# First layer's experts: results scattered plainly into two buffers and added on chip

## The diff under test

- The adding scatters into X become plain scatters, into one of two new HBM buffers: Y1 for m = 0, Y2 for m = 1. Both are in the tokens' order, with spare rows behind. GpSimd's waits for the stores of x and for the first half's adds are gone; at the end it waits for both halves (`laid`).
- The eight stores of x in the middle of the stage are taken out of SP's queue. The loads of the sorted rows that stood behind them move up.
- When all scatters of a half have landed, SP loads the buffer's 4096 rows back in four pieces of 512 KB: Y1 into the room of `rows`, Y2 into that of `xT`.
- VectorE adds a piece (128 partitions by 1024 elements) to x on chip: the four of Y1 behind the blocks 66, 69, 72 and 75 of the loop, the four of Y2 after the loop. Before the loop it waits for the last `residual`.
- SP then stores the four groups of x to X, 512 KB each, and waits for them.

```diff
@@ -4200,6 +4200,7 @@
     CHUNKS = NB * len(SH)
     WR, CUT = 768, 384
     ALL = 2 * BLOCKS
+    BACK = [ALL - 12 + 3 * g for g in range(GROUPS)]
     with Stage(nc, name) as st:
         ident = st.sb("ident", [128, 128])
         tri = st.sb("tri", [128, 128])
@@ -4282,7 +4283,9 @@
         residual = st.sem("residual")
         x_stored = st.sem("x_stored")
         scattered = [st.pool_dma_sem(16 * AT) for m in range(2)]
-        added = st.pool_dma_sem(16 * ALL)
+        laid = [st.pool_dma_sem(16 * BLOCKS) for m in range(2)]
+        y_in = [[st.sem(f"y_in{m}_{g}") for g in range(GROUPS)] for m in range(2)]
+        summed = st.sem("summed")
         xs_in = [st.sem(f"xs_in{n}") for n in range(len(LOTS))]
         xi_done = st.sem("xi_done")
         first_laid = st.sem("first_laid")
@@ -4298,6 +4301,8 @@
         R8, STEP, JOTA, PCOL, TID = PARTS
         lot_of = [n for n, (a, z) in enumerate(LOTS) for j in range(a, z)]
         XS = [S["XS"], S["XS2"]]
+        YS = [S["Y1"], S["Y2"]]
+        came = [rows[:, :, 0:D], xT[:].rearrange("p b (k c) -> p (b k) c", c=D)]
 
         def batch(b):
             return slice(b * TILES, (b + 1) * TILES)
@@ -4323,10 +4328,6 @@
                 for m in range(2):
                     sp.dma_start(XS[m], W["XS_fill"]).then_inc(filled, 16)
                 sp.dma_start(wall[:], W["L0_wg"].rearrange("(e p) c -> p e c", p=128)).then_inc(w_in, 16)
-                out = X.rearrange("(b k p) c -> b p k c", k=TILES, p=128)
-                for b in range(NB):
-                    sp.wait_ge(residual, b + 1)
-                    sp.dma_start(out[b], x[:, batch(b)]).then_inc(x_stored, 16)
                 for m in range(2):
                     scattered[m].wait(sp, 16 * AT)
                     for n, (a, z) in enumerate(LOTS):
@@ -4335,6 +4336,17 @@
                             sp.wait_ge(xi_done, n + 1)
                         sp.dma_start(xs[:, a:z], XS[m][a * 128:z * 128].rearrange("(j p) c -> p j c", p=128)
                                      ).then_inc(xs_in[n], 16)
+                for m in range(2):
+                    laid[m].wait(sp, 16 * BLOCKS)
+                    if m == 0:
+                        sp.wait_ge(residual, NB)
+                    back = YS[m][0:N].rearrange("(g k p) c -> g p k c", k=GT, p=128)
+                    for g in range(GROUPS):
+                        sp.dma_start(came[m][:, g * GT:(g + 1) * GT], back[g]).then_inc(y_in[m][g], 16)
+                for g in range(GROUPS):
+                    sp.wait_ge(summed, GROUPS + g + 1)
+                    sp.dma_start(tiles[g], x[:, g * GT:(g + 1) * GT]).then_inc(x_stored, 16)
+                sp.wait_ge(x_stored, 16 * GROUPS)
 
             @block.gpsimd
             def _(pool):
@@ -4354,15 +4366,14 @@
                     for k in range(AT):
                         pool.indirect_dma_start(out=XS[m], out_offset=bass.IndirectOffsetOnAxis(ap=sloti[:, m, k:k + 1], axis=0),
                                                 in_=rows[:, k], in_offset=None).then_inc(scattered[m].sem, 16)
-                pool.wait_ge(x_stored, 16 * NB)
                 for j in range(ALL):
-                    if j == BLOCKS:
-                        added.wait(pool, 16 * BLOCKS)
+                    m = j // BLOCKS
                     pool.wait_ge(xi_done, lots_before(j) + 1)
                     pool.wait_ge(y_done, j + 1)
-                    pool.indirect_dma_start(out=full, out_offset=bass.IndirectOffsetOnAxis(ap=xi[:, j:j + 1], axis=0),
-                                            in_=ys[:, j], in_offset=None, compute_op=ALU.add).then_inc(added.sem, 16)
-                added.wait(pool, 16 * ALL)
+                    pool.indirect_dma_start(out=YS[m], out_offset=bass.IndirectOffsetOnAxis(ap=xi[:, j:j + 1], axis=0),
+                                            in_=ys[:, j], in_offset=None).then_inc(laid[m].sem, 16)
+                for m in range(2):
+                    laid[m].wait(pool, 16 * BLOCKS)
 
             @block.tensor
             def _(pe):
@@ -4650,8 +4661,17 @@
                         v.tensor_copy(wg[:, j % 4, CUT:WR], wall[:, bass.ds(e, 1), CUT:WR].rearrange("p o c -> p (o c)")
                                       ).then_inc(second_laid, 1)
 
+                def add_back(m, g):
+
+                    r = slice(g * GT, (g + 1) * GT)
+                    v.wait_ge(y_in[m][g], 16)
+                    if m == 1:
+                        v.wait_ge(summed, g + 1)
+                    v.tensor_tensor(x[:, r], x[:, r], came[m][:, r], ALU.add).then_inc(summed, 1)
+
                 v.wait_ge(which_done, 2)
                 v.wait_ge(w_in, 16)
+                v.wait_ge(residual, NB)
                 lay(0)
                 lay(1)
                 for j in range(ALL):
@@ -4666,6 +4686,10 @@
                         v.wait_ge(down_done, j - 1)
                     v.tensor_tensor(h[:, j % 2], su[:, j % 2], psH[j % 2][:, 256:512], ALU.mult).then_inc(h_done, 1)
                     lay(j + 2)
+                    if j in BACK:
+                        add_back(0, BACK.index(j))
+                for g in range(GROUPS):
+                    add_back(1, g)
 
 
 def name_of(kind, what):
@@ -4748,6 +4772,8 @@
         "XW": nc.dram_tensor("XW", [N + CAP, ROWX], F32).ap(),
         "SLOT": nc.dram_tensor("SLOT", [EX, CAP], F32).ap(),
         "PX": nc.dram_tensor("PX", [128, 512], F32).ap(),
+        "Y1": nc.dram_tensor("Y1", [N + SORTED, D], F32).ap(),
+        "Y2": nc.dram_tensor("Y2", [N + SORTED, D], F32).ap(),
         "PT": nc.dram_tensor("PT", [2, 128, 128], F32).ap(),
         "XNT": nc.dram_tensor("XNT", [D, N], F32).ap(),
         "XN": nc.dram_tensor("XN", [N, D], F32).ap(),
```

## What the kernel has to compute

```python
x = x + 0.5 * _L0_ffn_ref(_layernorm(x, axis=-1), L0_ffn_gate_w, ...)

logits = x_flat @ gate_w.T
scores = jax.nn.softmax(logits, axis=-1)
_, topk_ids = jax.lax.top_k(scores, NUM_EXPERTS_PER_TOK)       # 2 of 8
w = scores * in_topk
h = jax.nn.silu(g) * u                                         # per expert
out = jnp.einsum('neh,ne->nh', expert_out, w)
out = out + shared_weight * shared                             # shared expert with its own gate
```

## The kernel as it stood

| | us |
|---|---|
| median of 3 runs | 5144.22 |
| lowest, highest | 5108.32, 5184.21 |
| the profiled execution, its own time | 5157.45 |
| its span | 5155.8 |

### Its profile

One profiled execution on the slowest core, in us unless ns is written; L12 is line 12 of the kernel. 1 busy time (PEld: TensorE's weight loads), 2 busy tenths in 40 slices (PEclk: granted clock), 3 DMA queues, 4 the chain that ended last, 5 costly groups with the idle time before them and its releaser, 6 DMA issues. The chain is left out here.

```text
span 5155.8 us, 79006 instructions
## 1 busy us (share of the span) xinstructions
PE 3643.1 (71%) x27027; PEld 2286.8 (44%) x27066; DVE 2488.5 (48%) x6272; ACT 1679.0 (33%) x3293; POOL 1786.9 (35%) x2260
## 2 busy tenths in 40 slices
PE   7917999999793868299987686554535572888755
PEld 4904656666582655134433464353235350222234
DVE  4523535555542565254444374433343813777671
ACT  1702434444262212054443121132104110655411
POOL 4852222221285434443332253552026151211114
PEclk9956869999896986599998797567657655999865
DMA  4536868888443012222221003232033342111124
GB/s 144 82 73 203 242 178 242 254 250 247 144 95 46 5 47 67 51 59 71 52 67 38 27 11 99 37 103 66 0 104 62 93 96 81 55 62 60 61 81 95
DMA packets 475991, 496.52 MB, mean 96 GB/s; under 512 B 46038, under 2 KB 435740, under 8 KB 473340
## 3 DMA queue, kind: packets, MB, share of 16 engines
q1 hardware_dynamic: 389340, 418.23, 27.6%
q0 software_dynamic: 82816, 67.11, 8.3%
q10 hardware_dynamic: 3456, 6.29, 0.3%
HBM read 289.78 MB, written 226.90 MB: 100 GB/s over the span
## 5 line engine op out<-in xcount | busy, mean ns | idle before, releaser
L3593 DVE CUSTOM_DVE_ANT_0 a_t<-a_psR,a_pos 128x512 f32<-128x512 f32 x512 | 332.2, 686 | 191.7 <-PE a_psR L3371 66.2
L3486 ACT ACTIVATE a_pT<-a_psR 128x1024 f32<-128x1024 f32 x256 | 262.0, 1024 | 471.9 <-PE a_psR L3400 471.9
L1704 DVE TENSOR_REDUCE a_mx<-a_psR 128x2 f32<-128x1024 f32 x256 | 300.9, 1218 | 97.7 <-PE a_psR L1543 86.5
L1635 ACT ACTIVATE a_pT<-a_psR 128x1024 f32<-128x1024 f32 x256 | 260.9, 1024 | 218.5 <-PE a_psR L1561 215.1
L3394 PE MATMUL a_psR<-a_ident,a_t 128*128 128x128 f32 x2048 | 315.6, 303 | 8.2 <-ACT a_pT L3486 6.6
L3394 PEld LDWEIGHTS a_psR<-a_ident,a_t 128*128 128x128 f32 x2048 | 248.2, 154 | 96.2 <-issue 52.7
L3828 POOL DMA_INDIRECT X<-m_ys,m_xi x156 | 247.1, 1584 | 73.8 <-issue 45.8
L4363 POOL DMA_INDIRECT X<-m_ys,m_xi x156 | 245.9, 1576 | 55.8 <-issue 45.0
L3286 POOL CAST a_mz<-a_mx 128x8 bf16<-128x8 f32 x64 | 13.9, 218 | 698.0 <-DVE a_mx L3593 631.1
L3602 DVE COPY a_rp<-a_psR 128x766 f32<-128x766 f32 (+1 forms) x128 | 113.7, 888 | 252.4 <-PE a_psR L3355 243.5
L1230 DVE TENSOR_REDUCE a_mx<-a_psR 128x1 f32<-128x512 f32 (+1 forms) x256 | 147.3, 617 | 173.0 <-PE a_psR L1012 172.5
(11 more groups left out here) (558 smaller groups left out, 9231.2 us busy)
## 6 DMA issues: line engine op xcount, KB each, us to landing
PR<-a_rp SPq DMA_DIRECT2D x96, 766.0 KB, 5.7
a_pos<-PR SPq DMA_DIRECT2D x64, 768.0 KB, 6.8
a_pos<-PR SPq DMA_DIRECT2D x64, 512.0 KB, 6.4
XS<-in_XS_fill_dram SPq DMA_DIRECT2D x8, 2574.0 KB, 12.6
m_xs<-XS SPq DMA_DIRECT2D x32, 528.0 KB, 5.4
a_spreadi<-INV SPq DMA_DIRECT2D x32, 512.0 KB, 7.4
PR<-a_rp SPq DMA_DIRECT2D x32, 510.0 KB, 5.1
r_wgu<-in_L_wgu_dram SPq DMA_DIRECT2D x64, 192.0 KB, 2.4
```

What stands on the lines that cost most here:

```text
L1635: a_.activation(pT[:, n % PTB, 2 * pair:2 * pair + 2], psR[x % RING][:], ACT.Exp).then_inc(exp_done, 1)
L1704: v.tensor_reduce(mx[:, u // 4 % 2, u % 4, 2 * pair:2 * pair + 2], psR[x % RING][:], AX.X, ALU.max, negate=True).then_inc(max_done, 1)
L3486: a_.activation(pT[:, n % PTB, 2 * pair:2 * pair + 2], psR[ring["T", n, pair] % RING][:], ACT.Exp).then_inc(exp_done, 1)
L3593: v.tensor_tensor_reduce(out=t[:, n % 4, g], in0=psR[ring["S", n, pair] % RING][:, e], in1=pos[:, it, g], scale=1.0, scalar=-3e38, op0=ALU ...
```

## Expected

GpSimd's issue of adding scatters was taken to bound the stage. Savings of 39.4 and 40.2 us in its two passes, 79.6 together, off a median of 5144.2 gave 5064.6, rounded to 5065 us; range 5020 to 5112.

## Measured

| | before | after |
|---|---|---|
| median, us (20 runs each) | 5157.85 | 5079.65 |
| lowest to highest | 5108.32 to 5223.24 | 5025.56 to 5189.69 |
| profiled execution | 5157.45 | 5104.25 |
| its two passes of the stage | 294.98, 293.79 | 259.87, 259.20 |

A forecast was written before the change was run, and what follows sets the result against it.

The forecast's parts named there:

- What bounds, and the scatters' price: Stage's end: GpSimd's issue rate sets it; plain scatters come 1.276 us apart, adding ones 1.934.
- The data are there at 246.4 ... neither alone decides: Loop's end: GpSimd could start its last scatter at 246.4, just when the last result is there.
- The new wait on `residual` costs nothing: Before the loop: VectorE made those sums itself, so waiting for them adds 0 us.
- 8.2 us earlier for both passes: Loop: with xs loaded earlier, the last result starts at 246.0 instead of 254.21, counted in each pass.
- Adds in the loop: Four Y1 adds behind blocks 66 to 75 cost 0.4 us each, 1.6 in all, bounds 0 and 3.6.
- The tail: After Y2's scatters land: loads, adds and stores that nothing covers take 16 us, bounds 13 and 22.
- rival 3: Tail: loads of freshly scattered rows and stores obstruct each other, 32 us instead of 16, total 5097 us; chance 0.14.
- The drain: Stage's end: GpSimd's queue drain of 5.28 us starts 16 us before the last store, so it is covered.
- Sum: 20.9 us after the last result, loop 8.2 earlier: 39.4 and 40.2 saved in the passes, together 79.6.
- Rival 2: Loop: VectorE's weight copies delay every scatter, pace 1.636 us, only 27 us saved, total 5117 us; chance 0.07.
- Rival 4: Loop's start: something other than xs is late, so no earlier start; 63 us saved, total 5081 us; chance 0.11.

The follow-up runs named there:

- e2: The kernel before with the add left out of its 156 scatters into X, so they overwrite; passes of 254.3 and 256.1 us, whole time 5111.3 us.
- e7: The changed kernel with the add put back into its scatters, into Y1 and Y2 filled with zeros; passes of 302.8 and 304.4 us, whole time 5196.98 us.
- e6: The changed kernel with the wait for `residual` at the first add and VectorE's first two weight copies ahead of the last shared product; passes 256.1 and 256.2 us.
- e8: The changed kernel with e6's edits and the four Y1 adds behind the landing of Y2's scatters; passes 252.3 and 251.4 us, median 5108.33 us.
- e10: The same kernel as e8, timed on another occasion; passes of 253.1 and 251.4 us, median 5090.25 us.
- e1: The kernel before with only the first half's loads of xs moved ahead of the eight stores of x; passes of 294.4 and 293.0 us.
- e3: The changed kernel with VectorE's wait for the last `residual` moved from ahead of its first weight copies to the first add; passes of 256.8 and 256.6 us.
- e9: The changed kernel with the four Y1 adds moved behind the loop and behind the landing of Y2's scatters; passes of 256.8 and 254.7 us.
- e4: The changed kernel with the four Y1 adds moved behind the loop, without waiting for Y2's scatters to land; passes of 260.0 and 258.2 us.

## Review

### Why the prediction was right, and where its steps were off

- **What bounds, and the scatters' price: right.** 979 ns and a pitch of 1.26 (1.276 predicted); the first at 147.27 (148.14). e2 and e7 show the cause.
- **"The data are there at 246.4 ... neither alone decides": wrong.** The last result was ready at 251.37, not 248.0, and GpSimd took 105.5 us for its 77 steps where its own pace needs 97: it waited for the data (0.94 at 243.86, in the rows of the last section) and was held up by the adds. Over the six passes of the changed kernel it took 102.2 to 105.5. Only with a faster loop (e6, e8, the second pass of e10) did GpSimd decide.
- **"The new wait on `residual` costs nothing": the step that failed.** VectorE did make those sums, and the wait itself took 0.05 us, but the expert's number is read behind it. That lengthened TensorE's wait from the 1.42 and 1.31 of e1 to 2.5 to 2.7, and all six passes of the changed kernel then began at half the clock; without the wait (e3) one of two passes did. The loop's place was right (mean 117.5 after the stage's start; 129.0 - 11.7 = 117.3 predicted), but from first block to first result took 5.0, mean of six passes, instead of 3.8.
- **8.2 us earlier for both passes: mis-sized for the second.** It was worked out from the first pass; the second pass of before began its loop 2.8 us sooner. The mean over both: last result 3.8 earlier with the adds, where the sum had 8.2 - 1.6 = 6.6.
- **Adds in the loop: right.** 1.2 to 1.5, 1.6 predicted; Y1's loads went out at 197.59 and VectorE never waited for them in the loop.
- **The tail: right.** From the first load of Y2 to the branch behind the last store 270.5 - 255.05 = 15.5 (16), then 1.1 (0.9); loads 6.2 us to landing, stores 4.9. The tail did not double: rival 3 falls. Scatter and landing took 3.7 rather than 2.4, since GpSimd's last scatter started 1.4 behind the last result. The rest is 20.3 in the mean, 19.3 predicted without the adds.
- **The drain: right in place, wrong in size.** 9.05 instead of 5.28, and covered either way.
- **Sum.** 2.8 less from the loop and 1.0 more behind it: 36.0 a pass instead of 39.8, or 72 a run, by the mean of three profiled executions. The medians differ by 78.2, 6 more than the passes give; that this lies so near the 79.6 forecast is luck.
- **Rival 2 (copies holding GpSimd): falls at its size.** 961 ns in e9, with a copy of 0.36 us in every block. It is there in a few scatters: the last section has one of 1.14 us.
- **Rival 4 (the loop doesn't start earlier): half of it is what happened.** Another thing was late, VectorE's first copies, though some 4 us of the gain stayed.

### What to carry to other kernels

Where an indirect transfer with an add sets a stage's pace and room is left on chip, two plain scatters and a dense add are worth a tail that nothing covers: here the last scatter of the first pass came 44 us earlier (252.81 instead of 297.06), and what follows it took 9 longer. Before calling a wait free, look at what is queued behind it on its engine: here not the wait but the read of a register behind it was late, and TensorE then waited over 2 us and started each pass at half its clock. When the bound is removed, the next one lies a few microseconds on; judge it by parts of a stage, since the medians of a program with this spread don't show 13 us.

### What the runs showed of the hardware that was not expected

- **VectorE's add of two tiles held GpSimd's scatters up.** Scatters that started while an add of 1.22 us ran took 1.00 to 2.02 us (the changed kernel, e4, e6); in e9, where none did, the mean was 0.96. A weight copy does the same on its small scale: of e9's 156 scatters, two took 1.11 and 1.14, and both started early in a copy. First an add in the changed kernel, then a copy in e9, each with the scatter that met it:

```profile
243.10 1.22 DVE L4670 TENSOR_TENSOR m_x<-m_x,m_rows 128x1024 f32<-128x1024 f32 x1
243.86 1.30 POOL L4373 DMA_INDIRECT Y<-m_ys,m_xi  x1 [0.94 <-ACT m_ys L4510]
```

```profile
1495.49 0.36 DVE L4661 COPY m_wg<-m_wall 128x384 f32 x1 [0.36 <-issue]
1495.54 1.14 POOL L4373 DMA_INDIRECT Y<-m_ys,m_xi  x1 [0.30 <-issue]
```

In both, and for the add at 242.85 in e6, the scatter ended 0.83 to 0.84 us after VectorE's instruction did (245.16 after 244.32, 1496.68 after 1495.85, 244.90 after 244.07). The prediction had from the Trainium skill, "SBUF — State Buffer", section "Who interferes with whom", of `tensor_tensor` only that it has no two-port mode and would spare them. The same section says that a VectorE instruction with two SBUF inputs contends with a GpSimd instruction that reads SBUF, but infers that descriptor writing is not touched; these runs show that a scatter with its index in SBUF is.
- **The drain of GpSimd's queue depends on what went before:** 5.28 us behind adding scatters in the kernel before and in e1, 9.05 behind plain ones in e2, e8, e9 and the changed kernel, 6.15 behind adding ones in e7. Between the kernel before and e2 the add alone differs. In e2 nothing covers it.
- **The clock at the loop's start.** After waits of 2.5 to 2.7 us in the changed kernel the granted clock was 0.50 (1.2 GHz) for the first two or three blocks; after 0.45 in e6 and e8 it was 1.00 (2.4 GHz) from the first block on. In between, 1.42 and 1.31 (e1) and 1.31 (e3) left it at 1.00, and 1.49 (e3) was followed by 0.51 over the first 3 us. These few cases make no rule.
